# Moving the weight casts to another stage and splitting one wait of the output projection

### What is the reference?

```python
xn = _layernorm(x)
c_q = xn @ w_q_down                      # 4096 -> 1536
q_nope, q_rope = c_q @ w_q_up_nope, rope(c_q @ w_q_up_rope)    # 32 heads
c_kv = xn @ w_kv_down                    # 4096 -> 512
k_rope = rope(xn @ w_k_rope)             # 64 wide, one for all heads
q_lat = einsum('bhsd,hdr->bhsr', q_nope, wuk)
scores = (q_lat . c_kv + q_rope . k_rope) / sqrt(192)          # causal
out = softmax(scores) @ c_kv, then per head @ wuv
attn = out @ w_out                       # 4096 -> 4096
G = softmax over the 16 best of 64 of (xn @ Wr.T)
ffn = 2 * ((xn . A) * G) . B             # rank 16 per expert
result = x + attn + ffn
```

### What was edited?

The 16 casts of w_out and the 16 of B are no longer issued at the start of the key/value stage; one of each now follows the issue of a head's weight loads, for heads 0 to 15. In the output projection, the attention output's eight load chunks get a semaphore each, and TensorE waits for each chunk ahead of the first matmul that reads it, and for hg after the first 64 matmuls, in the first group of the first weight block. Before, it waited for all ten loads together.

```diff
-        for gi in range(16):
-            cast(WOUTC[gi], WOUT[gi])
-            cast(B2C[gi], B2[gi])
-
...
             dma("gpsimd", f"gk{h4}", wukb4[h4][:], WUK[h * 128:(h + 1) * 128, :])
             nk = dma("gpsimd", f"gk{h4}", wuvb4[h4][:], WUVT[h])
             load_done[h] = (nq, nk)
+            if h < 16:
+                cast(WOUTC[h], WOUT[h])
+                cast(B2C[h], B2[h])
...
+        yc_n = {}
         for ai in range(8):
-            dma("sync", "ya", attn3[:, 4 * ai:4 * (ai + 1), :],
-                ATS[:, 4 * ai:4 * (ai + 1), :])
+            yc_n[ai] = dma("sync", f"yc{ai}", attn3[:, 4 * ai:4 * (ai + 1), :],
+                           ATS[:, 4 * ai:4 * (ai + 1), :])
         dma("sync", "ya", hg3[:, 0:4, :], HGS[:, 0:4, :])
         d_pre = dma("sync", "ya", hg3[:, 4:8, :], HGS[:, 4:8, :])
-        kb.wait("tensor", "ya", d_pre)
...
                 for fc in range(32):
+                    if dt == 0 and oc == 0 and fc % 4 == 0:
+                        for f2 in fns:
+                            kb.raw("tensor", f2)
+                        fns = []
+                        kb.wait("tensor", f"yc{fc // 4}", yc_n[fc // 4])
                     for th in range(2):
...
+                if dt == 0 and oc == 0:
+                    kb.wait("tensor", "ya", d_pre)
                 for rc in range(8):
```

More of the change, by code:

```diff
@@ L140, in build_nc @@
                      "g0", "g1", "gk0", "gk1", "gk2", "gk3", "gw0", "gw1",
-                     "yd0", "yd1", "yo0", "yo1", "gc", "gq"]
+                     "yd0", "yd1", "yo0", "yo1", "gc", "gq",
+                     "yc0", "yc1", "yc2", "yc3", "yc4", "yc5", "yc6", "yc7"]
         sems = {nm: es.enter_context(nc.semaphore(nm)) for nm in sem_names}
```

### What did one profiled run look like?

The page is one execution under the profiler, slowest core; times in us unless marked ns, Lnnn a source line. Parts: engine busy times, 40 slices in busy tenths (PEclk is TensorE's granted clock), DMA queues, the critical chain, the costliest instruction groups (busy, mean ns, idle before and its releaser), DMA issues.

```text
span 5659.5 us, 78829 instructions; the slowest of 8 cores (5601.6 to 5659.5 us)
## 1 busy us (share of the span) xinstructions
PE 4704.3 (83%) x27024; PEld 2226.3 (39%) x27024; DVE 2310.2 (41%) x4604; ACT 1691.6 (30%) x3075; POOL 99.8 (2%) x190
## 2 busy tenths in 40 slices
PE   1976953645685999999999999999999999588888
PEld 1432321323343444444444444444444444233333
DVE  3010132322342555555565556555655565211111
ACT  4000000322342444444444444444444444100000
POOL 0000000000000000000000000000000000000000
PEclk7988976877897999999999999999999999799999
DMA  5335514989633000000000000000000000333332
GB/s 136 67 56 104 113 27 81 173 151 151 142 131 117 1 12 12 8 6 12 12 5 8 12 12 1 12 12 12 1 12 12 12 1 5 122 103 101 101 104 85
DMA packets 151220, 318.08 MB, mean 56 GB/s; under 512 B 36672, under 2 KB 110656, under 8 KB 132352
## 3 DMA queue, kind: packets, MB, share of 16 engines
q0 software_dynamic: 24096, 137.38, 13.9%
q1 hardware_dynamic: 126752, 175.66, 10.0%
HBM read 363.59 MB, written 85.98 MB: 79 GB/s over the span
## 4 chain that ended last, share of the span: by engine, by line
PE 71%; DMA 10%; DVE 7%; issue 4%; ACT 4%; DVEq 2%; another core or an unknown queue 1%; SPq 1%; ACTq 1%; POOL 0%; POOLq 0%
PE ps L994 17%; PE ps L919 17%; PE ps L1225 8%; PE ps L425 7%; DMA xbuf<-xkv 6%; PE ps L925 5%; PE ps L972 4%; PE ps L684 3%; DMA wbuf<-wqn 2%; PE ps L1231 2%; PE ps L571 2%; PE ps L928 1%; DVEq L61 1%; DVE stats L937 1%; ACT probsb L958 1%
## 5 line engine op out<-in xcount | busy, mean ns | idle before, releaser
L919 PE MATMUL ps<-ckvfm,qlat 128*128 128x512 bf16 x4608 | 1105.9, 381 | 55.5 <-ACT probsb L958 32.8
L994 PE MATMUL ps<-ckvtm,probsT 128*128 128x512 bf16 x4608 | 1102.1, 380 | 16.4 <-DVE stats L937 8.1
L958 ACT ACTIVATE probsb<-ps,stats 128x1024 bf16<-128x1024 f32 (+1 forms) x640 | 652.4, 1019 | 511.7 <-DVE stats L937 511.1
L994 PEld LDWEIGHTS ps<-ckvtm,probsT 128*128 128x128 bf16 x4608 | 418.3, 98 | 600.6 <-issue 176.6
L919 PEld LDWEIGHTS ps<-ckvfm,qlat 128*128 128x128 bf16 x4608 | 420.2, 98 | 492.0 <-issue 100.0
L1225 PE MATMUL ps<-attn_cat,woutb 128*128 128x512 bf16 x2048 | 480.3, 398 | 54.8 <-DMA hgD<-hg_scr 54.8
L942 DVE TENSOR_REDUCE stats<-ps 128x1 f32<-128x1024 f32 (+1 forms) x384 | 419.2, 1092 | 35.7 <-issue 0.9
L972 PEld LDWEIGHTS ps<-idb,probsb 128*128 128x128 bf16 x4608 | 309.7, 98 | 154.1 <-issue 6.8
L86 ACT COPY probsT<-ps 128x1024 bf16<-128x1024 bf16 x320 | 296.3, 926 | 230.1 <-PE ps L972 230.1
L972 PE MATMUL ps<-idb,probsb 128*128 128x128 bf16 x4608 | 361.9, 219 | 0.0
L925 PE MATMUL ps<-krdup,qropefm 64*128 64x512 bf16 x1152 | 358.2, 382 | 0.0
(11 more groups left out here) (144 smaller groups left out, 3966.6 us busy)
## 6 DMA issues: line engine op xcount, KB each, us to landing
xbuf<-xkv SPq DMA_DIRECT2D x64, 1024.0 KB, 20.7
wout_c<-wout POOLq DMA_DIRECT2D x16, 2048.0 KB, 23.1
woutb<-wout_c POOLq DMA_DIRECT2D x16, 2048.0 KB, 9.3
xbuf<-xown SPq DMA_DIRECT2D x16, 1024.0 KB, 9.5
xdb<-xown SPq DMA_DIRECT2D x64, 256.0 KB, 3.3
out_own<-outb SPq DMA_DIRECT2D x64, 256.0 KB, 2.2
wbuf<-wqd POOLq DMA_DIRECT2D x12, 1024.0 KB, 8.2
wbuf<-wqn POOLq DMA_DIRECT2D x32, 384.0 KB, 5.0
```

What stands on the lines that cost most here:

```text
L919: st=(rc == 0): e.matmul(o, l, r, start=st, stop=False))
L958: e.activation(o, i, ACT.Exp, bias=b, accum_out=l))
L994: e.matmul(o, l, r, start=st, stop=sp))
```

### How fast was the old version?

| what | us |
|---|---|
| median of 2 runs | 5651.52 |
| the runs | 5649.55 to 5653.49 |
| the profiled execution, its own time | 5661.03 |
| its span on the slowest core (core 3) | 5659.5 |
| spans of the 8 cores | 5601.6 to 5659.5 |
| TensorE matmul busy | 4704.3 (83%) |
| VectorE busy | 2310.2 (41%) |
| ScalarE busy | 1691.6 (30%) |
| on the chain that ended last: TensorE | 71% |
| on the chain that ended last: DMA | 10% (xbuf<-xkv alone 6%) |

### Did it help?

Change in run time: -3.1%.

| | before | after |
|---|---|---|
| undisturbed runs, us | 5649.55 to 5674.96 | 5483.81 to 5489.10 |
| ratio after/before, 95% interval | | 0.9691 [0.9676, 0.9707] |
| span of core 3 in the profiled run, us | 5659.5 | 5481.9 |

What follows compares the result with a forecast made beforehand. Loads bound the key/value stage's first part, TensorE nearly its second; TensorE was 2887 of 3000 us busy in attention. -170 - 10 + 20 - 18 = -178, eased to about -172 us from 5651.5: 5480 us, range 5445 to 5530.

Steps and rivals of the forecast that it cites:

- The stage: Key/value stage: without casts, 2075 matmuls at 6.29 per us take 330 us, 170 us less; first loads 10 us more.
- the first loads: Start of the key/value stage: its first loads, freed of the casts, could give 10 us more.
- The start of attention: Start of attention: head 1's weights queue behind the first 2 MB cast, beside 8 MB already delaying the query; +20 us.
- The output projection: Output projection: with a wait per chunk, the first 64 matmuls (some 25 us) overlap the wait for hg; -18 us.
- Attention: Attention: cast pairs are hidden, DMA being 0.04 busy and loads having some 190 us before they are needed; 0 us.
- The rival: Attention: casts slow it through memory traffic or TensorE's clock, giving back 170 us, near 5650 us; within 2% got 0.10.
- The amount taken off: Whole sum: a little off for dependences of the key/value stage's own, from -178 us to about -172 us.

### Why was the prediction right?

**Main cause.** The kernel went from about 5660 to 5486 us because the key/value stage lost 186 us (851.9 to 665.9 us on core 3). In that stage 16 pairs of weight casts ran beside the loads of the input rows on the same DMA engines: they took 61.6% of the engines' time, a 1 MB row load needed 28.4 us instead of 10.0 us, and TensorE did 4.15 matmuls per us instead of 6.24. With the casts left in the stage and the row loads left out, TensorE did 6.12 per us and the kernel took 5498.4 us: the casts did their harm through the late loads. With half of the casts moved, the stage ended 82 us later than with all of them moved.

The Trainium skill, "DMA: Bandwidth & Descriptors", section "Issuing engines are not separate DMA queues", says that DMAs started by different engines run on the same 16 DMA engines and interleave. The trace agrees: the casts' queue at 61.6% and the row loads' queue at 28.7% made the engines 0.90 busy, though GpSimd issued one and SyncE the other.

**The stage, forecast -180 us, measured -186 us.** The step was to take the rate of the stage's own second half, after the casts, as the rate that the first half would reach. That rate, 6.29 matmuls per us, was already that of the stage without casts; the new first half reached 6.24. (The 20.7 us that the forecast read for a row load beside the casts is the median of all 64; beside the casts it was 28.4 us.) The 500 us of the slow stretch gave 167 us (2075 / 6.24 = 333 us), the first loads and the tail of the slow stretch the other 19 us, where 10 were forecast.

How much of the 167 us was TensorE's clock and how much was waiting can be read from the busy time. The granted clock was 0.76 over the slow stretch and is 0.92 now; a matmul held TensorE 302.3 / 2075 = 146 ns before and 430.3 / 3119 = 138 ns after, which is 16 us of the 167. The rest, some 151 us, was idle time. The clock rose together with TensorE's busy time (302 to 430 us of 500). In the kernel without row loads it was 0.91 with the casts running, so the casts themselves don't lower it.

**The start of attention, forecast +20 us, measured +21.5 us: the number held, most of the mechanism did not.** The forecast put it down to head 1's weights, which queue behind the first cast, and gave no working for the 20 us. GpSimd did stand 48.0 us at a wait for that cast before it issued them, but this held TensorE for only 2.5 us more than before. The other 19.0 us came ahead of it: head 0's query, issued 0.7 us before the cast, landed 48.9 us after its issue instead of 29.9 us, while the DMA queue of the casts moved 2.36 MB. With the casts two heads later that queue moved 0.51 MB until the query landed, after 33.2 us, and the start took 48.2 us, against 66.3 us with the change and 44.8 us before. So the forecast had the wrong wait: the one that grew was the wait for the query, which it named only as already there. That its 20 us came out is luck.

**The output projection, forecast -18 us, measured -15.1 us.** The forecast let the first 64 matmuls run while the loads were still coming, at 0.4 us each, some 25 us. That was misread: 0.4 us is one matmul's own duration, and they overlap; the 64 took 16.0 us, so no more than 16 us could be hidden. After the hidden values (hg) had landed, the rest of the group took 7.2 us instead of 19.9 us, so the split gave 12.7 us; eight of the 64 matmuls still stand behind the wait for hg. The other 2.4 us are loads that landed sooner, 49.3 us after attention's last store instead of 51.7 us; with the casts moved and the wait not split it was 45.8 us, so this differs from run to run. Without the split, and with the casts moved all the same, TensorE waited 48.7 us there instead of 36.1 us, and the cores' median span was 10 us longer.

**Attention, forecast 0, measured +2.7 us of 3035.** The rival, that the casts slow attention as they slowed the loads and the kernel ends near 5650 us, fell: TensorE was busy 2885 us of 3000 with the casts and 2887 us without, at a granted clock of 0.99 both times. In the 1100 us that held most of the casts it was busy 1060 us, against 1057 us in the same stretch before. No wait of TensorE behind attention's start ended in a transfer, with the casts or without: the keys lie on the core, and what is fetched per head has some 190 us to come (3038 us for 16 pairs of heads).

**The amount taken off, "a little" (6 us) for dependences of the stage's own,** was not needed: without it the sum is -178 us, and the traces differ by 177.6 us. That they agree so closely is luck in part. The stage gave 6 us more than its term; the projection gave 3 us less, and attention and its start cost 4 us more.

**What stays open.** Whether the row loads lost to the casts at the DMA engines or in the memory behind them. The engines were 0.91 busy, so the engines' time fits, but no run had one without the other. Nor is it shown why the query at the start of attention lost so much to one cast. A pacing of the casts within the stage, one pair per tile of rows, was not tried.

### What carries over to other kernels?

The same 16 pairs of casts cost 186 us in a stage that was waiting for its own loads, and 2.7 us, with 21.5 us at the start, in one whose loads had time to spare: count a stage's DMA share with and without a background transfer, and move it to where the share is near zero. When a stage has a stretch with a disturbance and one without, the rate of the clean stretch can forecast the gain, as it did here (180 against 186 us): compare work done per us, not busy shares. Put a long transfer, and a wait for it, behind the small loads that the next stage needs first: two heads later was worth 18 us here. And when the chain of waits names the wait that ended last, look at the waits ahead of it too: here the larger one was for another load.

### What had not been expected

- A cast from DRAM to DRAM held the DMA engines 2.8 times as long per MB of its result as the row loads per MB (7.8 us against 2.8 us of all 16 engines; 3.9 us per MB that it reads).
- The casts gained less from the row loads being away than the row loads from theirs: the median landing of a 2 MB cast went from 23.0 to 16.5 us in the stage (15 casts each), that of a row load from 28.4 to 10.0 us.
- With the wait split, the projection's first wait is for its weights (25.1 us), not for any of the ten loads that it used to wait for; the last one is still for the hidden values.
- One cast, issued 0.7 us after a 256 KB query load, went with a landing 19 us later (48.9 against 29.9 us).
